# A graph network on one core: two of eight source comparisons of the adjacency build move to GpSimd, and part of a scatter moves behind the build

**Trace summary.** The page is one execution under the profiler, slowest core; times in us unless marked ns, Lnnn a source line. Parts: engine busy times, 40 slices in busy tenths (PEclk is TensorE's granted clock), DMA queues, the critical chain, the costliest instruction groups (busy, mean ns, idle before and its releaser), DMA issues.

```text
span 2962.1 us, 47868 instructions
## 1 busy us (share of the span) xinstructions
PE 2454.9 (83%) x9398; PEld 1570.0 (53%) x9399; DVE 1735.3 (59%) x4279; ACT 1063.5 (36%) x3018; POOL 1854.3 (63%) x1739
## 2 busy tenths in 40 slices
PE   6999976477777769999989999999877766755993
PEld 5888853255555544445544454444555555544772
DVE  7765558899999970000344321011587777777888
ACT  1222221298888860000000010000133333336994
POOL 4777777777777771000027777774177777776995
PEclk9999989699999989999999999999798888887997
DMA  4000010255555556443434435445177777775993
GB/s 131 3 4 3 3 25 3 82 183 182 185 183 182 184 182 180 128 135 98 131 104 125 127 105 139 134 137 154 44 227 214 220 219 213 221 214 161 270 267 110
DMA packets 425667, 415.57 MB, mean 140 GB/s; under 512 B 85386, under 2 KB 411489, under 8 KB 424929
## 3 DMA queue, kind: packets, MB, share of 16 engines
q1 hardware_dynamic: 367681, 348.28, 37.8%
q0 software_dynamic: 57888, 66.23, 9.7%
HBM read 247.08 MB, written 167.17 MB: 140 GB/s over the span
## 4 chain that ended last, share of the span: by engine, by line
PE 54%; POOL 14%; SPq 10%; issue 10%; DMA 6%; DVE 5%; ACT 1%; DVEq 0%; ACTq 0%; POOLq 0%
PE psum L927 27%; POOL gath L651 9%; SPq L501 7%; PE psum L1043 7%; PE psum L739 6%; POOL rows_by_pair L612 5%; DMA gath<-gat_rows,rec 4%; PE psum L724 3%; PE psum L919 2%; SPq L495 2%; PE psum L798 1%; PE psum L857 1%; PE psum L715 1%; DMA adjacency<-merged 1%; PE psum L887 1%
## 5 line engine op out<-in xcount | busy, mean ns | idle before, releaser
L637 POOL DMA_INDIRECT rows_by_dst<-rec,place x392 | 382.0, 975 | 529.7 <-DVE place L1472 402.3
L927 PE MATMUL psum<-a_t,acc 128*128 128x512 f32 (+1 forms) x1400 | 553.7, 551 | 0.0
L651 POOL DMA_INDIRECT gath<-gat_rows,rec x416 | 403.6, 970 | 214.8 <-issue 110.4
L622 POOL DMA_INDIRECT rows_by_low_digit<-rec,place x392 | 441.3, 1126 | 128.1 <-issue 128.1
L857 PE MATMUL psum<-rhot,lw 128*128 128x256 f32 x1440 | 381.0, 418 | 160.3 <-ACT lw L1114 122.1
L612 POOL DMA_INDIRECT rows_by_pair<-rec,place x392 | 386.4, 986 | 160.0 <-issue 126.3
L857 PEld LDWEIGHTS psum<-rhot,lw 128*128 128x128 f32 x1440 | 276.5, 206 | 264.8 <-ACT lw L1114 160.9
L927 PEld LDWEIGHTS psum<-a_t,acc 128*128 128x128 f32 x1400 | 257.3, 195 | 272.1 <-issue 268.3
L1580 DVE SCALAR_TENSOR_TENSOR merged<-merged,same_of,psum 128x256 f32<-128x256 f32 x720 | 309.3, 476 | 31.2 <-PE psum L857 19.0
L927 PE MATMUL psum<-a_t,x 128*128 128x512 f32 (+1 forms) x700 | 294.2, 548 | 0.0
L1114 ACT ACTIVATE lw<-lhot,recs_pair 128x128 f32<-128x128 bf16 x720 | 236.8, 387 | 95.0 <-DVE lhot L1563 75.5
(11 more groups left out here) (321 smaller groups left out, 3394.2 us busy)
## 6 DMA issues: line engine op xcount, KB each, us to landing
a_t<-adjacency SPq DMA_DIRECT2D x450, 256.0 KB, 2.7
adjacency<-merged SPq DMA_DIRECT2D x721, 128.0 KB
gat_h_by_edge<-gath SPq DMA_DIRECT2D x104, 528.0 KB, 4.0
gath<-gat_h_by_edge SPq DMA_DIRECT2D x104, 528.0 KB, 4.8
gath<-gat_rows,rec POOLq DMA_INDIRECT x416
rows_by_pair<-rec,place POOLq DMA_INDIRECT x392
rows_by_low_digit<-rec,place POOLq DMA_INDIRECT x392
rows_by_dst<-rec,place POOLq DMA_INDIRECT x392
```

The costliest lines, as they stand in the source:

```text
L622: pool.indirect_dma_start(out=rows_low, in_=rec[:, c, :], out_offset=bass.IndirectOffsetOnAxis(ap=place[:, 1, c:c + 1], axis=0), in_offset ...
L637: pool.indirect_dma_start(out=rows_dst, in_=rec[:, c, :], out_offset=bass.IndirectOffsetOnAxis(ap=place[:, 0, c:c + 1], axis=0), in_offset ...
L651: pool.indirect_dma_start(out=gath[:, g % 4, c % 4, :], out_offset=None, in_=hh_dram, in_offset=bass.IndirectOffsetOnAxis(ap=rec_i[:, c, 0 ...
L927: i = pe.matmul(sums[b], table_g[:, w, b * P:(b + 1) * P], a_t[:, q % NA, 0:width(g)], start=False, stop=w == USED - 1)
```

**Old kernel.**

| what | value |
|---|---|
| time, median of 3 | 2963.4 us (2963.27 to 2964.57) |
| the profiled execution | 2963.91 us, span 2962.1 us |
| adjacency build, from the start of the span | 572 to 1095 us |
| busy in those 523 us: VectorE | 485.63 us |
| busy in those 523 us: ScalarE | 463.65 us |
| busy in those 523 us: GpSimd | 405.59 us |
| busy in those 523 us: TensorE matmuls | 380.96 us |
| granted TensorE clock there | 0.93 of full |
| first matmul of the first hop | 1103.15 us |
| TensorE busy, 1175 to 1470 us | 295.00 of 295 us, clock 1.00 |
| last scatter of L622 issued | 1124.68 us |
| DMA share, build / first hop from 1175 us | 0.56 / 0.44 |

**Reference program.**

```python
for i in range(3):                       # L0, 50,000 edges
    msg = H[src] * edge_weight[:, None]
    Hn = segment_sum(msg, dst, 3125)
    Hn = Hn @ Wn[i].T + bn[i]
    Hs = H @ Ws[i].T + bs[i]
    H = Hn + Hs
    if i != 2:
        H = elu(H)
x = layernorm(x + H)
h = (x @ W.T).reshape(n, 8, 32)          # L1, 8 heads
alpha = sum(h[src] * a_src) + sum(h[dst] * a_dst) + sum(relu(edge_attr @ edge_W.T + edge_b) * h[dst])
attn = segment_softmax(leaky_relu(alpha), dst)
out = layernorm(x + segment_sum(h[src] * attn, dst) + bias)
```

**Patch.** VectorE now compares the source positions of four blocks of a step (RA, before five), GpSimd of two (RG, with one tensor_scalar each), and ScalarE of two (before three). GpSimd does these comparisons between the scatters of L622: 28 scatters first (ahead), then a wait until slo is ready, then for each of the 90 steps the two comparisons and three scatters, and the last 94 scatters behind the steps, where the first hop runs. The separate semaphore of VectorE's source one-hots is dropped; both of its one-hot operations now count on s_l.

```diff
--- before.py
+++ after.py
@@ -45,7 +45,9 @@
 STEPS = NS // U
 HALF = NS // 2
 TRASH = 8
-RA = 5
+RA = 4
+RG = 2
+ROUND_SCATTERS = 3
 PIECE = 56
 PAD_STEP = 18
 FINAL = [(0, 9, 9), (9, 18, 18), (18, USED, 21)]
@@ -212,7 +214,7 @@
         lhot = sb("lhot", [P, 2, U, P], BF16, work)
         lw = sb("lw", [P, 2, U, P], F32, work)
         merged = sb("merged", [P, U, SW], F32, work)
-        apart = sb("apart", [P, U - RA, SW], F32, work)
+        apart = sb("apart", [P, U - RA - RG, SW], F32, work)
         work.close()
 
         ht_t = sb("ht", [P, 2 * NC * HEADS])
@@ -325,10 +327,10 @@
         s_x = sem("x_loaded")
         s_xt = sem("x_transposed")
         s_xT = sem("x_transpose_stored")
-        s_l = sem("dst_onehot_made")
+        s_l = sem("step_onehots_made")
         s_lw = sem("dst_onehot_weighted")
-        s_r = sem("src_onehot_made")
         s_far = sem("src_distance_squared")
+        s_r3 = sem("src_onehot_made_on_gpsimd")
         s_r2nd = sem("src_onehot_clipped")
         s_bmm = sem("step_block_summed")
         s_mrg = sem("step_block_merged")
@@ -624,7 +626,20 @@
                     out_offset=bass.IndirectOffsetOnAxis(ap=place[:, 1, c:c + 1], axis=0),
                     in_offset=None).then_inc(s_low, 16)
 
-            for i in range(EC):
+            ahead = 2 * SEGS
+            for i in range(ahead):
+                by_low(i)
+            pool.wait_ge(s_lo, 9)
+            for t in range(STEPS):
+                if t >= 2:
+                    pool.wait_ge(s_bmm, U * t - U)
+                for j in range(RA, RA + RG):
+                    s = t * U + j
+                    nc.gpsimd.tensor_scalar(rhot[:, t % 2, j, :], iota_f[:, 0:SW], slo[:, s:s + 1], None,
+                                            ALU.is_equal).then_inc(s_r3, 1)
+                for i in range(ahead + ROUND_SCATTERS * t, min(ahead + ROUND_SCATTERS * (t + 1), EC)):
+                    by_low(i)
+            for i in range(ahead + ROUND_SCATTERS * STEPS, EC):
                 by_low(i)
             pool.wait_ge(s_low, 16 * EC)
             pool.wait_ge(s_scat, 16 * EC)
@@ -846,12 +861,14 @@
                 pass
 
             def step_blocks(t, p, cold):
-                pe.wait_ge(s_r, t + 1)
+                pe.wait_ge(s_l, 2 * t + 2)
                 for j in range(U):
                     s = t * U + j
                     pe.wait_ge(s_lw, s + 1)
-                    if j >= RA:
-                        pe.wait_ge(s_r2nd, t * (U - RA) + j - RA + 1)
+                    if RA <= j < RA + RG:
+                        pe.wait_ge(s_r3, t * RG + j - RA + 1)
+                    if j >= RA + RG:
+                        pe.wait_ge(s_r2nd, t * (U - RA - RG) + j - RA - RG + 1)
                     if not (cold and p == 0 and j < 4):
                         pe.wait_ge(s_mrg, s - 3)
                     pe.matmul(bank[j % 4][:, 0:SW], lw[:, p, j, :], rhot[:, p, j, :], start=True, stop=True).then_inc(s_bmm, 1)
@@ -1104,7 +1121,7 @@
                 store_g(0, w)
 
             def weigh(t, p, cold):
-                act.wait_ge(s_l, t + 1)
+                act.wait_ge(s_l, 2 * t + 1)
                 if cold:
                     act.wait_ge(s_lo, 9)
                 else:
@@ -1113,14 +1130,15 @@
                     at = HALF * (j % 2) + U // 2 * t + j // 2
                     nc.scalar.activation(lw[:, p, j, :], lhot[:, p, j, :], ACT.Copy,
                                          scale=recs_pair[:, bass.ds(at, 1), 2]).then_inc(s_lw, 1)
-                    if j >= RA:
-                        n = t * (U - RA) + j - RA
+                    if j >= RA + RG:
+                        own = U - RA - RG
+                        n = t * own + j - RA - RG
                         if not (isinstance(t, int) and t == 0):
-                            act.wait_ge(s_r2nd, n - (U - RA) + 1)
-                        nc.scalar.activation(apart[:, j - RA, :], iota_f[:, 0:SW], ACT.Square,
+                            act.wait_ge(s_r2nd, n - own + 1)
+                        nc.scalar.activation(apart[:, j - RA - RG, :], iota_f[:, 0:SW], ACT.Square,
                                              bias=slo_neg[:, bass.ds(t * U + j, 1)]).then_inc(s_far, 1)
                         act.wait_ge(s_far, n + 1)
-                        nc.scalar.activation(rhot[:, p, j, :], apart[:, j - RA, :], ACT.Relu, bias=ones[:, 0:1],
+                        nc.scalar.activation(rhot[:, p, j, :], apart[:, j - RA - RG, :], ACT.Relu, bias=ones[:, 0:1],
                                              scale=-1.0).then_inc(s_r2nd, 1)
 
             weigh(0, 0, True)
@@ -1567,7 +1585,7 @@
                 if not cold:
                     dve.wait_ge(s_bmm, U * t - U)
                 v.tensor_tensor(rhot[:, p, 0:RA, :], slo[:, bass.ds(t * U, RA)].unsqueeze(2).broadcast_to([P, RA, SW]),
-                                iota_f[:, 0:SW].unsqueeze(1).broadcast_to([P, RA, SW]), ALU.is_equal).then_inc(s_r, 1)
+                                iota_f[:, 0:SW].unsqueeze(1).broadcast_to([P, RA, SW]), ALU.is_equal).then_inc(s_l, 1)
 
             def merge(t, first=False):
                 for j in range(U):
```

**Effect.** The kernel now needs 1.6% more time.

| | before | after |
|---|---|---|
| time, median (8 runs each) | 2963.34 us (2962.43 to 2964.57) | 3012.06 us (3007.52 to 3013.02) |
| ratio after / before | | 1.0162, 95% interval 1.0151 to 1.0173 |
| span of the profiled execution | 2962.1 us | 3010.0 us |
| first matmul of step 0 of the build | 573.36 us | 572.84 us |
| first and last store of the build issued | 575.8, 1098.5 us | 575.0, 1148.8 us |

The change made the kernel 48.7 us slower. The table places the loss: both builds start at the same time, the changed one ends 50.2 us later, and through the first hop the distance grows by only 0.5 us. Of these 50.6 us, 2.7 us are gained back behind the start of the second hop (the spans differ by 47.9 us); where was not looked into.

What follows compares the result with a forecast made beforehand. The prediction took SyncE's store queue, 5.81 us a step, to bound the build, with only the late start costing time: 2963.4 + 19 = 2982.4. It predicted 2982 us, range 2974 to 2998.

Steps and rivals of the forecast that it cites:

- No compute engine sets the pace before; SyncE's store queue does.: Adjacency build: SyncE's queue sets the pace, 0.727 us a store, 5.81 us a step of eight, waiting only 0.4 us for VectorE.
- The 0.297 us a step taken from VectorE is no gain.: Build: VectorE's comparison sheds 0.297 us a step, 26.7 us in 90 steps, off the path, so none counted as gain.
- Two comparisons of some 0.5 us on GpSimd, so a round of 5.4 us, under 5.81.: GpSimd in the build: three scatters with issue, 4.36 us, plus two comparisons make 5.4 us a round, so it keeps up.
- GpSimd's first comparison comes behind 28 scatters, and the wait of 19 us can't be made up.: Start of the build: block 4 waits from about 577 until some 596 to 598, a lasting loss of 19 us.
- The scatters left for the first hop cost nothing there.: First hop: the 94 scatters left run for some 120 us, well ahead of the second hop, at no cost.
- The rival that the prediction put far out: Build: comparisons of 0.9 us each make GpSimd the limit, at some 3010 us; no chance of its own given.

**Why the prediction was wrong.**

The prediction was 2982 us (2974 to 2998), 19 us slower; the kernel took 3012.06 us, 48.7 us slower. The direction and one of the two causes were right. The step that failed is that GpSimd's round of two comparisons and three scatters stays under the store queue's step (5.4 against 5.81 us): it took 6.175 us, because the comparison was priced at 0.5 us and took 1.135 us. That hid the larger cause.

**Main cause.** In the changed kernel GpSimd sets the pace of the adjacency build. It has to do two comparisons and three scatters in each of the 90 steps, one after the other, and that took 6.175 us a round, where SyncE's store queue, the limit before, takes 5.81 us. 0.365 us in 89 rounds is 32.5 us. With two scatters a round instead of three and nothing else changed, the kernel took 2979.93 us, 32 us less. The second cause is the late start: GpSimd issued 28 scatters before its first comparison, and TensorE stood still for 18.9 us at the fifth block of the build. With 8 scatters ahead instead of 28 the kernel took 2989.9 us, 22 us less. With both edits it took 2960.52 us, ratio 0.999 to the kernel before: the two causes are all of the loss. Their sum in the traces, some 19.5 + 32.5 us, less 3 us behind the last block, where VectorE's wait for the block read back fell from 7.69 to 4.74 us (presumably because fewer stores were then still under way), is 49 us, against the 50.2 us by which the first hop began later.

**No compute engine sets the pace before; SyncE's store queue does.** Right. In the kernel before, SyncE issued a store every 0.727 us and waited 0.4 us in 500 us for VectorE, although VectorE was busy 93% of the build. One more store of 32 bytes a step, 0.291 us of the queue's time, lengthened the stores of the build by 0.293 us a step and the kernel by 27.5 us. So the queue had no slack.

**The 0.297 us a step taken from VectorE is no gain.** Right; it became 0.245 us in fact, and ScalarE lost a pair of activations. With 8 scatters ahead and two a round, and so both losses gone, the kernel was 2.9 us under the kernel before and not 22 to 27 us. The gain is hidden behind the store queue.

**Two comparisons of some 0.5 us on GpSimd, so a round of 5.4 us, under 5.81.** This is the step that failed. The estimate took 1.87 ns an element from GpSimd's product of 1024 elements. The comparison of 256 elements by a scalar of each partition took 0.92 us when nothing disturbed it and 1.135 us in the mean. Two of them are 2.26 us and not 1.0. The scatters, 4.36 us in the estimate, took 3.9 us, which covered a part of the error: the mean of 1.126 us for one came from a kernel in which 165 scatters of the build met VectorE's source comparison and took 1.33 us in the mean, while the 193 that did not took 0.96 to 0.98 us. An undisturbed pair of 1.85 us would have given a round of 3.9 + 1.85 = 5.75 us, just under the queue's step. What tipped it was contention: GpSimd's comparison is held up where VectorE is already at an operation with both inputs in SBUF when it begins. Pairs of GpSimd comparisons took 1.85 us without such an overlap and 3.23 us where VectorE's one-hot operations overlapped 1.67 us of them. With one input of VectorE's source comparison moved to PSUM, its own duration stayed (1240 to 1212 ns), 68 pairs that met it for 0.24 us and 3 that met it for 1.04 us took 1.84 us, GpSimd's comparison fell from 1135 to 952 ns, the round to 5.86 us, and the kernel from 3012.06 to 2985.03 us. Of the 30 us by which the prediction was short, 27 went with this one edit.

The order of the two engines decides which of them pays. In the kernel with two scatters a round, 39 GpSimd comparisons were already running when VectorE's destination one-hot operation, with both inputs in SBUF, began: they kept 0.92 to 0.95 us, and VectorE's operation took 0.83 us in the mean and up to 1.13 us, where it took 0.69 us without a comparison beside it.

The Trainium skill, SBUF — State Buffer, section "Who interferes with whom", states that a VectorE instruction with two SBUF inputs contends with a GpSimd instruction that reads SBUF, since its second input comes through the shared read interface, and that one with at most one SBUF input, outside the 2-port modes, does not. The trace agrees: VectorE's merges, with one input in PSUM, ran beside the comparisons and cost them nothing (a pair took 1.97 us with 1.79 us of merges beside it, and the 0.12 us above 1.85 us answers to an overlap of 0.26 us with VectorE's comparison), and the run with the input in PSUM agrees too.

The Trainium skill, GPSIMD Engine Reference, section "Engine selection", puts one-input elementwise work on GpSimd at roughly line rate. The trace does not agree at this size: 0.92 us for 256 elements is 3.6 ns an element undisturbed, three times VectorE's 1.16 ns (1485 ns for 1280 elements). The measurement decides for this shape. How much of the 0.92 us is a fixed cost of the instruction was not measured here, as all 180 have one size, so what larger tiles would take stays open.

**GpSimd's first comparison comes behind 28 scatters, and the wait of 19 us can't be made up.** Right in cause and size: 18.9 us of idle TensorE, 19.5 us of idle store queue, and 22 us less with 8 scatters ahead.

**The scatters left for the first hop cost nothing there.** Right within 0.5 us. The distance between the two kernels grew by 0.5 us between the start of the first hop and that of the second. With 184 scatters in the hop instead of 94, TensorE was busy without a gap from 1130 to 1330 us.

The rival that the prediction put far out, comparisons of 0.9 us that make GpSimd the limit at some 3010 us, named the right engine, and its price of a comparison was the undisturbed one. That its time came so near was luck: it added 1.8 us of comparisons to scatters of 4.36 us. With the 3.9 us that the scatters took, its round would have been 5.7 us, under the queue's step and without a cost; the contention, which it left out, made up the difference. The mistake behind the failed step was to take GpSimd's price from another operation of another size and to hold a margin of 0.4 us a round for safe, without asking which VectorE instructions would run beside it.

**What to carry to other kernels.**

Before work is moved off a busy engine, look for the queue or engine that never waits: here it was a DMA queue with no busy time in the profile, at 5.81 us a step, and work taken off VectorE brought 2.9 us at most. The engine that takes the work on must stay under that step with all that it has to do in turn, with the price of that very operation and shape, and with the operations of VectorE that will run beside it with two inputs in SBUF. A price read as a mean carries the contention of the kernel that it comes from: it was too high here for the scatters, and changed between 952 and 1506 ns for the comparison as the overlap changed. Where it has a queue of other work ahead, its first result comes behind that work: put no more ahead than fits before the consumer's start.

**What the runs showed of the hardware.**

- GpSimd's float32 is_equal with a scalar of each partition, 128 x 256, took 0.92 us undisturbed, while its product of two 128 x 1024 tensors takes 1.91 us: the price by element of one does not carry to the other.
- A pair of GpSimd comparisons that met VectorE's tensor_tensor operations with both inputs in SBUF took longer by most of the overlap (1.67 us of overlap, 1.38 us longer). With one input in PSUM this is gone, and VectorE's operation is no slower (1212 ns against 1240 ns). Where GpSimd's comparison had begun first, it kept its 0.92 to 0.95 us and VectorE's operation was the one prolonged, from 0.69 us to as much as 1.13 us.
- A DMA issue on SyncE's queue took 0.332 us for a block of 128 KB and 0.291 us for 32 bytes: at these two sizes the queue's cost differs by 12%, and with register work and waits a store of a block took 0.727 us of it.
- A scatter on GpSimd took 1126 ns in the mean of the kernel before and 1007 ns in the changed one, where 0.96 us is the undisturbed value in both. In the build of the kernel before, the 193 scatters beside which VectorE's source comparison did not run took 0.98 us at most, and the 165 beside which it ran took 1.33 us in the mean and up to 2.30 us. That this is the same contention as that of the comparisons is likely; no run shows it by itself.
